# A graph-network kernel: first stage one step earlier, filter bias written into PSUM by ScalarE, last normalisation on GpSimd

**Profile.** How to read it: one execution, slowest core, us unless ns; L and a number is a source line. 1 busy time by engine, 2 the same in 40 slices (tenths; PEclk the granted TensorE clock), 3 DMA queues, 4 the chain that set the end, 5 groups by cost and what they waited for, 6 DMA issues and landing times.

```text
span 444.8 us, 11290 instructions
## 1 busy us (share of the span) xinstructions
PE 384.3 (86%) x3022; PEld 340.6 (77%) x3054; DVE 393.5 (88%) x1773; ACT 320.5 (72%) x811; POOL 278.8 (63%) x710
## 2 busy tenths in 40 slices
PE   3589999899999999999999999999899998998832
PEld 2368888888888888888888888888788888887821
DVE  5858899999999999999999999999999999997632
ACT  2455777778778877778778787777788777887442
POOL 0375746766776666667766766767666667677500
PEclk9869999999999999999999999999999999999965
DMA  5110012221112122111112212111112212100000
GB/s 172 48 48 14 2 49 60 60 62 45 31 47 62 60 61 60 60 62 31 31 60 62 60 60 61 61 51 28 44 60 61 60 62 72 38 25 24 14 13 26
DMA packets 23537, 22.33 MB, mean 50 GB/s; under 512 B 2608, under 2 KB 23344, under 8 KB 23472
## 3 DMA queue, kind: packets, MB, share of 16 engines
q1 hardware_dynamic: 23472, 21.58, 16.3%
HBM read 17.38 MB, written 4.19 MB: 49 GB/s over the span
## 4 chain that ended last, share of the span: by engine, by line
POOLq 32%; issue 30%; POOL 29%; PE 4%; DVE 1%; ACT 1%; DMA 1%; DVEq 0%; SPq 0%; ACTq 0%
POOL OH L332 22%; POOLq L376 9%; POOLq L374 8%; POOLq L388 5%; POOLq L371 5%; POOLq L378 2%; POOL XB L355 2%; POOLq L380 2%; POOL RC L381 2%; POOL live L370 2%; PE AG L921 1%; PE H L921 1%; POOL usq L369 1%; PE Wb L921 1%; PE M L921 1%
## 5 line engine op out<-in xcount | busy, mean ns | idle before, releaser
L921 PE MATMUL AG<-OH,P 128*128 128x128 f32 x768 | 109.3, 279 | 5.7 <-POOL OH L332 5.7
L921 PEld LDWEIGHTS Wb<-packed,S 128*128 128x128 f32 x768 | 102.0, 193 | 3.4
L921 PE MATMUL Wb<-packed,S 128*128 128x128 f32 x768 | 101.9, 276 | 1.8 <-issue 0.2
L332 POOL TENSOR_SCALAR OH<-KEY,SV,RC 128x128 f32<-128x128 f32 x128 | 103.3, 816 | 0.0
L921 PEld LDWEIGHTS AG<-OH,P 128*128 128x128 f32 x768 | 95.7, 192 | 7.0 <-issue 6.9
L332 DVE TENSOR_SCALAR OH<-KEY,SV,RC 128x128 f32<-128x128 f32 x192 | 71.1, 372 | 3.5 <-DVE st L565 0.5
L671 DVE TENSOR_TENSOR P<-Wb,YT 128x512 f32<-128x512 f32 x96 | 65.4, 681 | 5.6 <-PE Wb L921 5.5
L365 POOL TENSOR_TENSOR Z<-V,X 128x256 f32<-128x256 f32 x32 | 23.2, 725 | 67.3 <-DVE V L592 67.3
L377 POOL TENSOR_SCALAR acc<-acc 128x12 f32<-128x12 f32 x160 | 34.3, 214 | 25.7 <-issue 25.7
L375 POOL TENSOR_TENSOR acc<-acc,usq 128x12 f32<-128x12 f32 x160 | 35.0, 219 | 24.2 <-issue 1.1
L516 ACT ACTIVATE S<-E 128x1536 f32<-128x1536 f32 x32 | 47.5, 1485 | 0.0
(11 more groups left out here) (128 smaller groups left out, 912.2 us busy)
## 6 DMA issues: line engine op xcount, KB each, us to landing
ADJ<-in_adjT SPq DMA_DIRECT2D x32, 128.0 KB, 2.1
XT<-in_xT SPq DMA_DIRECT2D x32, 128.0 KB, 2.6
X<-in_x SPq DMA_DIRECT2D x32, 128.0 KB, 2.2
ADN<-in_adj SPq DMA_DIRECT2D x32, 128.0 KB, 2.3
result<-OUT SPq DMA_DIRECT2D x32, 128.0 KB, 2.1
packed<-in_weights SPq DMA_DIRECT2D x1, 256.0 KB, 2.9
rows<-in_biases SPq DMA_DIRECT2D x1, 192.0 KB, 3.5
packed<-in_weights SPq DMA_DIRECT2D x1, 140.0 KB, 2.2
```

The lines of the kernel that those rows point to most:

```text
L332: return eng.tensor_scalar(OH[:, q, :], keys, value, w, ALU.is_equal, ALU.mult)
L921: return nc.tensor.matmul(o, w, m, start=start, stop=stop)
```

**Old kernel.**

| | before |
|---|---|
| time, median of 3 | 446.15 us (446.08 to 446.16) |
| profiled execution, its time / span | 446.64 / 444.8 us |
| PE busy | 384.3 us (86%) |
| DVE busy | 393.5 us (88%) |
| ACT busy | 320.5 us (72%) |
| POOL busy | 278.8 us (63%) |
| chain that ended last | POOLq 32%, issue 30%, POOL 29%, PE 4% |
| ACT output norm (OUT) | 27.8 us in 64 instructions |

**Reference program.**

```python
f_ij = jnp.exp(coeff * diff * diff)                 # 20 Gaussians of each edge length
rcut = 0.5 * (jnp.cos(d_ij * (math.pi / CUTOFF)) + 1.0) * (d_ij < CUTOFF)
y = x @ w_in2f
W = (ssp(f_ij @ fw1 + fb1) @ fw2 + fb2) * rcut[..., None]
agg = jnp.einsum('bjf,bijf->bif', y, W)
x = _layernorm(x + ssp(agg @ ow1 + ob1) @ ow2 + ob2)
norm_adj = adj / adj.sum(axis=-1, keepdims=True)
out = jnp.einsum('bnf,of->bno', jnp.einsum('bnm,bmf->bnf', norm_adj, x), W1) + b1
x = _layernorm(x + jnp.where(out >= 0, out, 0.01 * out))
```

**Change tried.** The loads, the keys and the sort of a pair (stage A1) run one step before its gather, with more buffers (ADJ 8 deep, M0 6, YT 4, OH 2) behind this. The one-hots are all made at the end of the step before the scatter. The selection SEL comes from one comparison: TensorE adds a steep ramp and the ranks into PSUM (REACH, END), and VectorE reads it. Instead of a bias matmul, ScalarE copies the filter bias into each PSUM bank, and the filter matmuls add to it. GpSimd evaluates the cutoff cosine in pairs of terms and computes the final normalised output, which ScalarE did. The core of the diff:

```diff
-        LAG = {"A": 0, "B1": 1, "B2": 2, "C1": 3, "N1": 4, "C2": 4, "N2": 5}
+        LAG = {"A1": -1, "A": 0, "B1": 1, "B2": 2, "C1": 3, "N1": 4, "N2": 5}
...
 # GpSimd
+            def cutoff(n):
+                after(pool, s["slots_ready"], n)
+                val = SV[:, n % RING, :]
+                nc.gpsimd.tensor_tensor(usq[:], val, val, ALU.mult)
+                nc.gpsimd.tensor_scalar(live[:], val, 0.0, None, ALU.is_gt)
+                nc.gpsimd.drain()
+                nc.gpsimd.tensor_tensor(usq2[:], usq[:], usq[:], ALU.mult)
+                for k in range(3):
+                    nc.gpsimd.tensor_scalar(lines[:, k, :], usq[:], COS[2 * k + 1], COS[2 * k], ALU.mult, ALU.add)
+                nc.gpsimd.drain()
+                nc.gpsimd.tensor_scalar(acc[:], usq2[:], COS[6], None, ALU.mult)
+                nc.gpsimd.drain()
+                for k in (2, 1, 0):
+                    nc.gpsimd.tensor_tensor(acc[:], acc[:], lines[:, k, :], ALU.add)
                     nc.gpsimd.drain()
+                    if k:
+                        nc.gpsimd.tensor_tensor(acc[:], acc[:], usq2[:], ALU.mult)
                         nc.gpsimd.drain()
...
+            def output(n):
+                pool.wait_ge(s["shift_ready"], n + 2)
+                if n >= RING:
+                    landed(pool, stored, n - RING)
+                for g in range(G):
+                    last = nc.gpsimd.tensor_scalar(OUT[:, n % RING, g * C:(g + 1) * C], Z2[:, g * C:(g + 1) * C],
+                                                   rstd[:, 1, g:g + 1], shift[:, 1, g:g + 1], ALU.mult, ALU.add)
+                last.then_inc(s["out_ready"], 1)
+
+            def step(u):
+                if on(u - 5):
+                    residual(u - 5)
+                if on(u - 1):
+                    marks(u - 1)
+                if on(u - 2):
+                    biased_input(u - 2)
+                if on(u - 5):
+                    output(u - 5)
+                if on(u):
+                    zero_rows(u)
+                    cutoff(u)
...
 # ScalarE
+            def bias_bank(n, g):
+                if g == 2:
+                    after(act, p_ready[0], n)
+                else:
+                    after(act, p_ready[g + 1], n - 1)
...
+                nc.scalar.copy(Wb[w_bank(n, g)][:].rearrange("p (t c) -> p t c", t=PER),
+                               b2_bc.unsqueeze(1).broadcast_to([N, PER, C])).then_inc(b2_ready[g], 1)
...
 # VectorE
+            def select(n):
+                after(v, s["rank_mm"], n)
+                after(v, s["keys_mm"], n - 1)
+                after(v, s["flags_ready"], n)
+                for g in range(G):
+                    last = nc.vector.scalar_tensor_tensor(SEL[:, g, :], REACH[:, g, :], END[:, g:g + 1], iota[:], ALU.min, ALU.is_gt)
+                last.then_inc(s["sel_ready"], 1)
+                nc.vector.tensor_scalar(news[:, 3:5], END, float(N), None, ALU.subtract).then_inc(s["news_ready"], 1)
+                nc.vector.tensor_scalar(table(n)[:, :, NV], REACH[:, :, 0], -1.0 / STEEP, 0.5, ALU.mult, ALU.add).then_inc(s["rank_ready"], 1)
...
+            # order of a step (a1 = u+1, a = u, b2 = u-2, n1 = u-4, n2 = u-5):
+            # rn, residual, scale, leaky (n1, n2); stats Z; select(a); times_y(b2, 0); stats Z2; keys(a1); moments;
+            # largest(a1); times_y(b2, 1); without_largest(a1); shift; next_largest(a1); times_y(b2, 2);
+            # slots(a); compare(a1); slot_values(a); count(a1); marks(u - 1); flags
...
 # TensorE
-            def w_group(t, r, rr, g):
-                pe.wait_ge(s["s_ready"], t - 1)
...
-                filter_out(rr, g, S, Wb[w_bank(r, g)][:]).then_inc(w_mm[g], 1)
+            def w_group(n, g):
+                after(pe, s["s_ready"], n)
+                after(pe, b2_ready[g], n)
+                for i in range(PER):
+                    last = mm(Wb[w_bank(n, g)][:, i * C:(i + 1) * C], S[:, n % RING, i, g * N:(g + 1) * N], fw2s,
+                              start=False, stop=True, skip=True)
+                last.then_inc(w_mm[g], 1)
...
+            def rank(n):
+                after(pe, s["cnt_ready"], n)
+                after(pe, s["y_ready"], n)
+                c = cnt[:, n % RING, :]
+                mm(REACH, ones_h[:], ramp[:].unsqueeze(1).broadcast_to([N, G, N]), stop=False)
+                mm(REACH, upper_k[:], c.unsqueeze(2).broadcast_to([N, G, N]), start=False)
+                mm(END, upper_i[:], c).then_inc(s["rank_mm"], 1)
```

More of the change, by code:

```diff
@@ L50 @@
 KEYS = 4
-UNROLL = 2 * RING
+STEEP = 256.0
+LOADS = 8
+MARKS = 6
+YS = 4
 FIRST = 2 * C + 4 + R
@@ L81, in build @@
         part = sb("part", [N, 1])
-        part5 = sb("part5", [N, 1])
+        place = sb("place", [N, NV - MAIN])
         ident = sb("ident", [N, N])
         upper = sb("upper", [N, N], BF16)
+        upper_k = sb("upper_k", [N, N], BF16)
+        upper_i = sb("upper_i", [N, N], BF16)
+        ramp_f = sb("ramp_f", [N, N])
+        ramp = sb("ramp", [N, N], BF16)
         ones = sb("ones", [N, N])
@@ L205, in build @@
         v_setup = sem("v_setup")
-        loadA = [sem(f"loadA{r}") for r in range(UNROLL)]
+        loadA = [sem(f"loadA{r}") for r in range(LOADS)]
         loadX = [sem(f"loadX{r}") for r in range(RING)]
@@ L219, in build @@
         p_ready = [sem(f"p_ready{g}") for g in range(GROUPS)]
-        oh_ready = [sem(f"oh_ready{g}") for g in range(GROUPS)]
+        oh_ready = [sem(f"oh_ready{g}") for g in range(2)]
         scat_mm = [sem(f"scat_mm{g}") for g in range(GROUPS)]
-        oh_pool = [sem(f"oh_pool{g}") for g in range(GROUPS)]
+        oh_pool = sem("oh_pool")
+        b2_ready = [sem(f"b2_ready{g}") for g in range(GROUPS)]
+        banks_written = sem("banks_written")
         flag_v = sem("flag_v")
@@ L244, in build @@
         AHEAD = 2
         def steps(step, lag=LAG["N2"]):
[L248 to L265, removed]
@@ L282, in load_d, with on, w_bank, load_a @@
-        def load_d(sp, n, r):
-            wait(sp, s["ns_ready"], n - 2)
-            sp.dma_start(ADN[:, r, :], adj[n]).then_inc(loadD[r], 16)
+            for u in range(-1, PAIRS + lag):
+                step(u)
+        def on(n):
+            return 0 <= n < PAIRS
+        def w_bank(n, g):
+            return (GROUPS * n + g) % 2
+        def load_a(sp, n):
+            after(sp, s["y_mm"], n - RING)
+            sp.dma_start(XT[:, n % RING, :], xT[n]).then_inc(loadA[n % LOADS], 16)
+            after(sp, s["key_ready"], n - LOADS)
+            after(sp, s["m0_ready"], n - LOADS)
+            after(sp, s["neg_ready"], n - LOADS)
+            after(sp, s["a2_mm"], n - LOADS)
+            sp.dma_start(ADJ[:, n % LOADS, :], adjT[n]).then_inc(loadA[n % LOADS], 16)
@@ L292, in _ @@
             sp.dma_start(rows[:], biases.partition_broadcast(N)).then_inc(c_dma, 16)
[L295 to L309, removed]
+            def step(u):
+                if u >= 0 and on(u + 1):
+                    load_a(sp, u + 1)
+                if on(u - 1):
+                    load_x(sp, u - 1)
+                if on(u - 3):
+                    load_d(sp, u - 3)
+                n = u - LAG["N2"] - AHEAD
+                if on(n):
+                    after(sp, s["out_ready"], n)
+                    sp.dma_start(out[n], OUT[:, n % RING, :]).then_inc(stored[n % RING], 16)
             steps(step, LAG["N2"] + AHEAD)
@@ L346, in _ @@
             pool.wait_ge(c_dma, 32)
[L348 to L370, removed]
@@ new lines, in residual, with marks @@
+            def residual(n):
+                after(pool, s["v_ready"], n)
+                after(pool, s["x1_ready"], n)
+                after(pool, s["out_ready"], n - 1)
+                nc.gpsimd.tensor_tensor(Z2[:], V[:], X1[:, n % RING, :], ALU.add).then_inc(s["z2_ready"], 1)
+            def marks(n):
+                after(pool, s["rc_ready"], n)
+                after(pool, scat_mm[2], n - 2)
+                for q in POOL_HOT:
+                    last = slot_mark(nc.gpsimd, n, q)
+                last.then_inc(oh_pool, 1)
@@ new lines, in biased_input, with zero_rows @@
+            def biased_input(n):
+                landed(pool, loadX, n)
+                after(pool, s["z_ready"], n - RING)
+                nc.gpsimd.tensor_tensor(pair(XB[:, n % RING, :]), pair(X[:, n % RING, :]),
+                                        ob2_bc.unsqueeze(1).broadcast_to([N, G, C]), ALU.add).then_inc(s["xb_ready"], 1)
+            def zero_rows(n):
+                if n == 0:
+                    pool.wait_ge(v_setup, 1)
+                after(pool, s["agg_mm"], n - RING)
+                after(pool, s["y_ready"], n)
+                nc.gpsimd.tensor_tensor(YW0[:, n % RING, :, :], YT[:, n % YS, 0:2 * G:2, 0:C],
+                                        W0_bc[:].unsqueeze(1).broadcast_to([N, G, C]), ALU.mult).then_inc(s["yw0_ready"], 1)
@@ L378, in step @@
[L378 to L387, removed]
@@ L388, in step @@
-                    nc.gpsimd.drain()
```

(296 more changed lines are left out.)

449 lines of the change are left out of this document (84 added, 365 removed).

**Outcome.** Change in run time: +1.5%.

| | before | after |
|---|---|---|
| time, median | 446.12 us | 452.56 us (452.38 to 452.92) |
| ratio to before, 95% interval | | 1.015 (1.0133 to 1.0168) |
| span of the profiled execution | 444.8 us | 450.5 us |

The changed kernel is 1.5% slower.

The account below looks back on a forecast made before the run. GpSimd was to become the bound at 10.8 + 1.6 - 0.9 = 11.5 us a pair, VectorE close behind; with 0.2 us of waits, 0.9 us less a pair, times 32 = 29 us, giving 417 us, range 402 to 435.

Parts of the forecast that it names:

- The forecast gain of 29 us: Whole kernel: 0.9 us less a pair, times 32 pairs, is 29 us.
- 0.2 us for remaining waits: Steady part: waits left over add only 0.2 us a pair to GpSimd's 11.5 us.
- the fullest engine sets the period: Steady part: GpSimd becomes the bound at 11.5 us a pair, with VectorE close behind.
- priced the bias copies: ScalarE: gains three bank writes at 0.55 us each, loses 0.9 us of output, and stays under 11 us.
- TensorE, put under 11 us: TensorE: loses three bias matmuls and stays under 11 us a pair.
- The term that the ends stay as they are: Start and end of the kernel, outside the steady part: no change in time.
- VectorE's relief: VectorE: from 12.3 to about 10.8 us a pair, by dropping SELa and moving SEL and news from GpSimd's wide adds.
- GpSimd's sum: GpSimd's work a pair: 10.8 + 1.6 for output - 0.9 for the cutoff = 11.5 us.
- The output was priced like the one-hot rows: GpSimd: two output operations come in at 0.80 us each, adding 1.6 us a pair.
- The cutoff polynomial was to fall: GpSimd: the 5.1 us chain gets shorter by about three steps of 0.35 us, -0.9 us.
- The rival named in the prediction: GpSimd: waits for shift and slots cost over 1.1 us a pair, time about 450 us; slower overall given 0.09.

**Why the prediction was wrong.**

**The main cause.** The forecast gain of 29 us did not come because ScalarE's two copies of the filter bias, 1.11 us a pair, stand in ScalarE's order ahead of the copy VB (the slot values, repeated for TensorE to transpose), and VB lies on a loop that sets the period of 12.67 us: from VectorE's selection SEL to the shift of the norms, through ScalarE to VB, through TensorE to the ranks, for which the next selection waits. VB could have run about 1.0 us earlier. With the same work and VB put ahead of the two copies the kernel took 431.99 us instead of 452.56, which is faster than the 446.8 us of the kernel before. With the bias put back on TensorE as matmuls it took 431.44 us (426.93 to 435.13). That the kernel came out above the one before is mostly a matter of its ends: of the 5.7 us that the traced span grew, 4.3 lie ahead of the first Gaussians and behind the last, and only 1.4 between.

**The moves, taken apart.** With both the bias back on TensorE and the output back on ScalarE, so with the new stage order and selection alone, the kernel took 451.43 us. Moving only the output to GpSimd brought it to 431.44 us, 20 us less. Writing the bias by ScalarE on top of that brought it to 452.56 us, 21 us more. So one part of the change earned what another lost. The output's gain comes from the same loop: on ScalarE its two instructions take 0.77 us of each round. With the bias copies kept and the output put back on ScalarE, the one execution took 502.8 us.

**The step that failed.** The prediction took each engine's work per pair, found GpSimd the fullest at 11.5 us, added 0.2 us for remaining waits, and so made the period 11.7 us and the time 417 us. The term that failed is the 0.2 us, and behind it the step that the fullest engine sets the period. GpSimd waited 0.59 us for the shift and 0.69 for the slot values, 1.28 in all, because both the shift and the slot values come out of that loop, and the period was 12.67 us. GpSimd bound in none of the variants: it waited for the slots in every round of each, 0.37 us with the bias back on TensorE, where the period was least at 11.85 us. The prediction priced the bias copies rightly (0.55 us each forecast, 0.55 to 0.60 measured) but counted them as harmless, because ScalarE as a whole had room. It had: ScalarE is busy 42.36 of 50 us. What it did not have is room at that place in its order. (TensorE, put under 11 us, was busy 44.79 of 50 us, 11.35 a pair.) The term that the ends stay as they are failed too, by 4.3 us.

**VectorE's relief was right, and worth nothing here.** The forecast was 10.8 us of VectorE's work a pair. Measured is the period less its one long wait, 12.67 - 2.06 = 10.6 us. The selection and the news row, SELa, SEL and news, fell from 2.27 to 0.77 us. What VectorE saved came back as idle time ahead of the selection, 2.06 us a pair, in which it waits for TensorE to write the ranks.

The Trainium skill, on the page Perfetto Trace Analysis (Identifying the Most-Contended Engine), says to take the engine with the highest occupancy and to optimise it first. Here the trace does not bear this out as a rule for the next step: VectorE, the busiest engine before, went from 88% to 77% of the span and the time rose by 1.5%, since the loop was the limit at once.

**GpSimd's sum came out near, by two errors that cancel.** That is luck. The output was priced like the one-hot rows at 1.6 us and took 0.88, so 0.45 us an instruction where a one-hot of the same 128x128 takes 0.80. The cutoff polynomial was to fall from 5.1 to 4.2 us and takes about 4.9 (from its first operation at 210.42 to the end of its last at 215.35). With the bias on TensorE the period was 11.85 us, of which GpSimd waits 0.37 for the slots: 11.5 us of its own, as summed.

**The rival named in the prediction was a symptom, not the cause.** It was that GpSimd would wait for the shift and the slots, over 1.1 us a pair, and the time would be near 450 us. Its condition and its time came true: 1.28 us and 452.56 us. But the waits follow from the loop. When only ScalarE's order was changed, GpSimd's wait for the shift was gone and the time fell by 20.6 us, with GpSimd's order and work the same; and when the output was taken off GpSimd, the time rose to 502.8 us.

**What is left open.** With VB ahead of the copies the kernel is still 15 us above the forecast: the period is 12.06 us instead of 11.7, and the ends stay longer. Behind the last Gaussians the span runs on for 42.7 us in the kernel before, 46.2 in the changed one, 47.0 with both moves undone, and 44.8 to 45.6 in the other variants. So the longer drain comes with what all of them share, the order of stages, the selection and the cosine; which of these it is, no run shows.

**What to carry to other kernels.**

When a change relieves the fullest engine, follow one round of the pipeline from an instruction to itself in the next period, through every engine that it crosses, before summing busy times: an engine with 15% of idle time can still set the period if a copy that nobody needs yet stands ahead of one that closes the loop. Put new work on an in-order engine behind the instruction that others wait for, into a gap where that engine itself waits. And test a bundle of moves apart, since a gain of 20 us and a loss of 21 us look like no change.

**What the runs showed of the hardware.**

An operation of GpSimd can double the time of one on VectorE that runs beside it, and more. KEY and M0 (a pair's keys and its mask of zeros, 128x256) took 0.41 and 0.29 us in the changed kernel, and 0.82 us each when GpSimd's 128x256 operations XB and YW ran at the same time. The mask of 22 columns took 0.76 us beside YW in the changed kernel, and 0.17 us in the run with the output back on ScalarE, where YW was already done. The line of the changed kernel:

```profile
221.68 0.76 DVE L813 TENSOR_TENSOR mask<-YT,place 128x22 f32<-128x22 f32 x1
```

For KEY and the mask, which read two operands from SBUF, this fits the Trainium skill, page SBUF — State Buffer (Who interferes with whom), by which a VectorE instruction with two SBUF inputs contends with a GpSimd instruction that reads SBUF, and the pair of ports that they share is locked exclusively. M0 reads one tensor, so this rule does not cover it. Nor was every reading GpSimd operation seen to do it: KEY's 0.41 us in the changed kernel ran wholly beside GpSimd's one-hots (216.30 to 219.54), which read their keys from SBUF, and its shortest time in that trace is 0.405 us. There the measurement differs from the rule.

Two GpSimd operations of one size differed in price: 128x128 with multiply and add took 0.45 us, with a comparison and multiply 0.80 us.
